# fp16 parts for the q, k, v and first FFN products, and a new order of the weight preparation, in a one-core fusion kernel

### What is the reference?

```python
h = clip(sum(abs(conv2x2(x))), 0, 1)             # 256 tokens of 256 per image
h = concatenate([h, txt], axis=1)                # S = 333
n = layernorm(h)
q, k, v = heads(n @ W_qkv.T + b_qkv)             # 16 heads of 16
probs = softmax(q @ k.T / 4 - slope[h] * abs(i - j))
h = h + (probs @ v) @ W_out.T + b_out
n = layernorm(h)
t1, s1 = ternary(w_fc)                           # -1, 0, 1 and a scale per row; 1024 x 256
r = maximum(n @ (t1 * s1).T + gate * (n @ v.T @ fast_b.T @ u.T), 0)
t2, s2 = ternary(w_proj)                         # 256 x 1024
h = h + (r * r) @ (t2 * s2).T
```

### What does the change do?

The four matrix pairs `wqkv`, `w1T`, `xT` and `x2T` become fp16 parts. The two weight pairs are multiplied by 64 first, and whoever takes the products out of PSUM divides by 64. The products of q, k and the first FFN layer get 333 columns instead of 334. `wo`, `o_normT`, `w2T` and `act_T` stay float32r. The biases and the gate come from DRAM, already repeated for all partitions, instead of through a broadcast of GpSimd. `wo` and `w_proj` are loaded later, and the second FFN layer's weights (scales, ternary rounding, transposes) are prepared in iteration 0 instead of -1. GpSimd adds the edges after the bias instead of before. ORDER is new, for all iterations.

```diff
+W_UNIT = 64.0
...
-    1: [0, "low_bv", 1, "otok3", "xt1", 2, "*scales1"],
-    2: [0, 1, "ont1", 2, "qk0"],
-    3: [0, 1, "proj0", "*tern0", 2, "*split"],
-    4: [0, 1, "qk1", "*high0", "proj1", "mt2", "*wo", 2, "*norm2"],
-    5: [0, "pv0", 1, 2, "*tern1", "qk2"],
-    6: [0, "qk3", "*tern2", "otok0", 1, "*normalize2", "low01", 2],
-    7: [0, "v01", 1, "*high1", 2, "*split", "x2t0", "x2t1", "*edges"],
-    8: [0, 1, "low23", "low45", 2, "pv1", "ffn0", "mt3"],
-    9: [0, 1, "*tern3", 2, "w1t0", "ffn1"],
-    10: [0, "ffn2", 1, "otok1", 2, "*square0", "ffn3", "low67", "*square2", "*scales2"],
-    11: [0, 1, "v2", "ffn4", "*round2", "*proj0", "ffn5", "*split", 2, "w1t1", "*square4"],
-    12: [0, "scale2", 1, "w1t2", "ffn6", 2, "ffn7", "*square6"],
-    13: [0, "mt0", 1, "*round6", "*proj1", 2, "*norm1", "w2t0", "pv2", "w2t1"],
-    14: [0, 1, 2, "ont0", "y0", "w1t3"],
-    15: [0, 1, "w2t2", 2, "*normalize1", "*split", "w2t3", "y1", "otok2"],
+    1: [0, 1, "otok3", "xt1", 2],
+    2: [0, "low_bv", 1, "ont1", "qk0", 2],
+    3: [0, 1, "*scales1", "proj0", "*split", 2],
+    4: [0, "qk1", "*tern0", "*high0", "*tern2", 1, "mt2", "proj1", 2, "*wo"],
+    5: [0, 1, "*norm2", "*tern1", "pv0", "qk2", 2],
+    6: [0, 1, "qk3", "*normalize2", "low01", 2, "*high1", "low23", "otok0", "v01"],
+    7: [0, 1, "x2t0", "*split", 2, "low45", "x2t1"],
+    8: [0, "*edges", 1, 2, "pv1", "ffn0", "mt3"],
+    9: [0, "w1t0", 1, 2, "ffn1"],
+    10: [0, 1, "ffn2", "*square0", "*tern3", "otok1", 2],
+    11: [0, "ffn3", "*scales2", "*square2", 1, "v2", "ffn4", "*round2", "*proj0", "scale2", "low67", "*split", 2],
+    12: [0, 1, "ffn5", "w1t1", "*square4", "ffn6", "*proj1", 2, "w1t2", "ffn7", "*square6"],
+    13: [0, 1, 2, "mt0", "*round6", "pv2", "*norm1", "w2t0"],
+    14: [0, "w1t3", 1, "w2t1", 2, "ont0", "y0", "w2t2"],
+    15: [0, 1, "*split", "w2t3", 2, "y1", "*normalize1", "otok2"],
...
                ffn="prev", y="prev")
@@ -80,14 +83,27 @@
 SQUARES = {"*square0": 0, "*square2": 2, "*square4": 4, "*square6": 6}
 PART_OF.update(pv3="prev", otok3="prev", ont1="prev", mt0="next", y2="late")
...
+LATER = "*scales2 *proj0 *proj1 scale2 w2t0 w2t1 w2t2 w2t3".split()
...
+            ("load", it < B - 2), ("weights", it == -1), ("second", it == 0))
...
-        def pair(name, shape):
-            return [sb(f"{name}_{part}", shape, F32R) for part in ("high", "low")]
-
-        wqkv = pair("wqkv", [P, NC, 3 * D])
+        def pair(name, shape, dt=F32R):
+            return [sb(f"{name}_{part}", shape, dt) for part in ("high", "low")]
+
+        wqkv = pair("wqkv", [P, NC, 3 * D], F16)
         wo = pair("wo", [P, NC, D])
-        w1T = pair("w1T", [P, NC, HID])
+        w1T = pair("w1T", [P, NC, HID], F16)
...
-        xT = pair("xT", [P, NC, SP3])
...
+        x2T = pair("x2T", [P, NC, SP3], F16)
...
-                sp.dma_start(bias_row[:, 0:D], bv).then_inc(qkv_loaded, 16)
-                sp.dma_start(bias_row[:, D:2 * D], bo).then_inc(qkv_loaded, 16)
-                sp.dma_start(bias_row[:, 2 * D:2 * D + 1], gate).then_inc(qkv_loaded, 16)
-                sp.dma_start(wo_raw, woT.rearrange("(c p) n -> p c n", p=P)).then_inc(qkv_loaded, 16)
+                sp.dma_start(bias_bc[:, :, :].rearrange("p a d -> p (a d)"), biases).then_inc(rows_loaded, 16)
...
                 sp.dma_start(w1_nat[:, :, :], w_fc.rearrange("(m p) d -> p m d", p=P)).then_inc(ffn_loaded, 16)
-                sp.dma_start(w2_nat[:, :, :], w_proj.rearrange("(c p) m -> p c m", p=P)).then_inc(ffn_loaded, 16)
+                sp.dma_start(wo_raw, woT.rearrange("(c p) n -> p c n", p=P)).then_inc(ffn_loaded, 16)
+                sp.dma_start(gate_bc[:, :], gate).then_inc(ffn_loaded, 16)
                 sp.dma_start(low_uT[0], uT[:, 0:HID // 2]).then_inc(ffn_loaded, 16)
                 sp.dma_start(low_uT[1], uT[:, HID // 2:HID]).then_inc(ffn_loaded, 16)
                 sp.dma_start(low_v, v).then_inc(ffn_loaded, 16)
                 sp.dma_start(low_bT, fast_bT).then_inc(ffn_loaded, 16)
+                sp.dma_start(w2_nat[:, :, :], w_proj.rearrange("(c p) m -> p c m", p=P)).then_inc(proj_loaded, 16)
 
...
-                if has("load", it):
-                    sum_edges(it + 2)
...
                 if has("load", it):
+                    sum_edges(it + 2)
...
-            pool.wait_ge(qkv_loaded, 16 * 7)
-            pool.partition_broadcast(bias_bc[:, :, :].rearrange("p a d -> p (a d)"), bias_row[:, 0:2 * D],
-                                     channels=P).then_inc(rows_ready, 1)
-            pool.partition_broadcast(gate_bc[:, :], bias_row[:, 2 * D:2 * D + 1], channels=P).then_inc(rows_ready, 1)
             pool.wait_ge(bounds_taken, 1)
             pool.tensor_tensor(root[:, :], ratio[:, :], mhalf[:, 0:NC], ALU.pow).then_inc(root_ready, 1)
-            pool.wait_ge(rows_ready, 2)
+            pool.wait_ge(rows_loaded, 16 * 6)
...
+                if isinstance(it, int) and it == -1:
+                    act.wait_ge(bias_scaled, 1)
...
-                                   ACT.Copy).then_inc(w1T_high, 1)
+                                   ACT.Copy, scale=W_UNIT).then_inc(w1T_high, 1)
...
-                    take(name, it, relu_T[:, n, :], func=ACT.Relu)
+                    take(name, it, relu_T[:, n, :], func=ACT.Relu, scale=1.0 / W_UNIT)
...
-            act.wait_ge(qkv_loaded, 16 * 7)
+            act.wait_ge(qkv_loaded, 16 * 3)
...
-                dve.tensor_tensor(bqk_sb[:, :], bqk_sb[:, :], qk_scale[:, :], ALU.mult).then_inc(bias_scaled, 1)
+                step(dve.tensor_tensor(bqk_sb[:, :], bqk_sb[:, :], qk_scale[:, :], ALU.mult))
+                dve.tensor_scalar(qk_scale[:, :], qk_scale[:, :], 1.0 / W_UNIT, None, ALU.mult).then_inc(bias_scaled, 1)
...
-                dve.tensor_tensor(parts[1][:, c, :], bank[k][:, 0:SP3], parts[0][:, c, :].bitcast(F32),
-                                  ALU.subtract).then_inc(drained[k], 1)
+                high_part = parts[0][:, c, :].bitcast(F32) if parts is o_normT else parts[0][:, c, :]
+                dve.tensor_tensor(parts[1][:, c, :], bank[k][:, 0:SP3], high_part, ALU.subtract).then_inc(drained[k], 1)
...
-                take(name, it, lambda ps: dve.tensor_tensor(
-                    v_next[:, t:t + n, :, 0:HD],
-                    ps[:, 0:n * D].rearrange("p (t h c) -> p t h c", t=n, h=H),
-                    bias_bc[:, 0, :].rearrange("p (t h c) -> p t h c", t=1, h=H).to_broadcast([P, n, H, HD]),
-                    ALU.add))
+                    dve.wait_ge(rows_loaded, 16 * 6)
+                take(name, it, lambda ps: dve.scalar_tensor_tensor(
+                    out=v_next[:, t:t + n, :, 0:HD],
+                    in0=ps[:, 0:n * D].rearrange("p (t h c) -> p t h c", t=n, h=H),
+                    scalar=1.0 / W_UNIT, in1=bias_bc[:, 0, :].rearrange("p (t h c) -> p t h c", t=1, h=H).to_broadcast([P, n, H, HD]),
+                    op0=ALU.mult, op1=ALU.add))
...
-                    take(name, it, lambda ps: dve.tensor_tensor(w1T[1][where], ps[:, :], w1T[0][where].bitcast(F32),
-                                                                ALU.subtract))
+                    take(name, it, lambda ps: dve.scalar_tensor_tensor(
+                        out=w1T[1][where], in0=ps[:, :], scalar=W_UNIT, in1=w1T[0][where], op0=ALU.mult, op1=ALU.subtract))
...
-                    take(name, it, lambda ps: dve.tensor_scalar(relu_T[:, n, :], ps[:, 0:S], 0.0, None, ALU.max))
+                    take(name, it, lambda ps: dve.tensor_scalar(relu_T[:, n, :], ps[:, 0:S], 0.0, 1.0 / W_UNIT,
+                                                                 ALU.max, ALU.mult))
...
-            dve.wait_ge(qkv_loaded, 16 * 7)
-            step(split(wqkv, wqkv_raw, everything))
+            dve.wait_ge(qkv_loaded, 16 * 3)
+            step(dve.tensor_scalar(wqkv[0][everything], wqkv_raw, W_UNIT, None, ALU.mult))
+            step(dve.scalar_tensor_tensor(out=wqkv[1][everything], in0=wqkv_raw, scalar=W_UNIT, in1=wqkv[0][everything],
+                                          op0=ALU.mult, op1=ALU.subtract))
...
-            pe.wait_ge(rows_loaded, 16 * 5)
...
+                if first and what == "exp" and isinstance(it, int) and it == 0:
+                    pe.wait_ge(rows_loaded, 16 * 6)
...
-                        ps[:, 0:SE], lambda a, c: wqkv[a][:, c, n * P:(n + 1) * P],
-                        lambda b, c: xT[b][:, c, 0:SE]))
+                        ps[:, 0:S], lambda a, c: wqkv[a][:, c, n * P:(n + 1) * P],
+                        lambda b, c: xT[b][:, c, 0:S]))
...
-                        ps[:, 0:SE], lambda a, c: w1T[a][:, c, n * P:(n + 1) * P],
-                        lambda b, c: x2T[b][:, c, 0:SE]))
+                        ps[:, 0:S], lambda a, c: w1T[a][:, c, n * P:(n + 1) * P],
+                        lambda b, c: x2T[b][:, c, 0:S]))
...
+        "biases_dram": np.tile(np.concatenate([a["L0_attn_b_qkv"][2 * D:], a["L0_attn_b_out"]]), (P, 1)),
```

(56 more changed lines are left out.)

### Where does the old version spend its time?

How to read it: one execution, slowest core, us unless ns; L and a number is a source line. 1 busy time by engine, 2 the same in 40 slices (tenths; PEclk the granted TensorE clock), 3 DMA queues, 4 the chain that set the end, 5 groups by cost and what they waited for, 6 DMA issues and landing times.

```text
span 1751.6 us, 53264 instructions
## 1 busy us (share of the span) xinstructions
PE 1599.0 (91%) x15622; PEld 1152.9 (66%) x15622; DVE 1322.9 (76%) x4840; ACT 1115.5 (64%) x2666; POOL 656.8 (37%) x523
## 2 busy tenths in 40 slices
PE   2688999999999999999999999999999999999985
PEld 1446667666666766767676666767666676676654
DVE  3867787778778777877787787788777877877742
ACT  1157666667666666766666667666666666667662
POOL 2223334434433444443334344333434433343222
PEclk9669999999999999999999999999999999999998
DMA  3112222112222121222212112221211222221100
GB/s 108 26 59 63 72 67 61 57 47 67 69 68 68 60 69 35 68 69 69 68 60 67 45 59 69 67 69 59 68 45 59 68 68 69 67 60 58 34 37 16
DMA packets 119746, 105.53 MB, mean 60 GB/s; under 512 B 29848, under 2 KB 110922, under 8 KB 119710
## 3 DMA queue, kind: packets, MB, share of 16 engines
q1 hardware_dynamic: 119710, 105.07, 19.5%
HBM read 22.88 MB, written 10.91 MB: 19 GB/s over the span
## 4 chain that ended last, share of the span: by engine, by line
PE 60%; SPq 14%; DVE 8%; issue 7%; DMA 4%; POOL 3%; ACT 3%; DVEq 0%; POOLq 0%; ACTq 0%
PE bank L1069 36%; SPq L421 13%; PE slot L1018 10%; PE bank L1042 7%; POOL act_T_low L512 3%; DMA q_aug<-max_rows 3%; DVE slot L819 2%; PE bank L1061 2%; PE bank L1079 2%; PE bank L1053 1%; PE slot L1023 1%; SPq L428 1%; DVE h_mid L911 1%; ACT qk L596 1%; DVE qk_parts L927 1%
## 5 line engine op out<-in xcount | busy, mean ns | idle before, releaser
L819 DVE CUSTOM_DVE_ANT_0 slot<-slot,dist 128x333 f32<-128x333 f32 (+1 forms) x1536 | 738.1, 528 | 118.6 <-PE slot L1018 103.6
L634 ACT ACTIVATE probsT<-slot 128x333 f32<-128x333 f32 (+1 forms) x1536 | 578.4, 441 | 141.3 <-PE slot L1023 139.7
L512 POOL TENSOR_TENSOR act_T_low<-relu_T,act_T_high 128x666 fp32r<-128x666 f32 x128 | 206.0, 1609 | 212.2 <-ACT relu_T L672 145.5
L1018 PE MATMUL slot<-q_aug,k_aug 62*128 62x333 f16 (+1 forms) x1536 | 243.8, 314 | 29.9 <-DMA q_aug<-max_rows 26.0
L1042 PE MATMUL bank<-probsT,v_sb 128*32 128x333 f32 (+1 forms) x3072 | 246.6, 454 | 11.5 <-DVE h_mid L915 6.0
L1018 PE MATMUL slot<-k_aug,q_aug 48*128 48x333 f16 (+1 forms) x1536 | 245.6, 316 | 9.1 <-DMA k_aug<-qk_parts 3.5
L819 DVE DVE_READ_ACCUMULATOR2_ANT row_max<- 128x1 f32 (+1 forms) x1536 | 214.1, 139 | 0.0
L1069 PE MATMUL bank<-w2T,act_T_high 128*128 128x256 f32 (+1 forms) x768 | 195.2, 292 | 17.0 <-POOL act_T_low L512 15.7
L1023 PEld LDWEIGHTS slot<-blocks 64*128 64x128 f16 (+1 forms) x3072 | 164.2, 102 | 39.4
L1069 PE MATMUL bank<-w2T,act_T_low 128*128 128x256 f32 (+1 forms) x768 | 186.5, 282 | 0.0
L1069 PE MATMUL bank<-x2T_high,w1T_high 128*128 128x334 f32 x512 | 182.6, 357 | 3.1 <-DVE x2T_low L811 1.3
(11 more groups left out here) (134 smaller groups left out, 3133.4 us busy)
## 6 DMA issues: line engine op xcount, KB each, us to landing
v_sb<-v_next SPq DMA_DIRECT2D x32, 768.0 KB, 3.7
q_aug<-qk_parts SPq DMA_DIRECT2D x768, 20.8 KB, 1.9
k_aug<-qk_parts SPq DMA_DIRECT2D x768, 20.8 KB, 1.9
h_old<-h_bias SPq DMA_DIRECT2D x32, 384.0 KB, 2.6
imgA<-x_dram SPq DMA_DIRECT2D x32, 256.0 KB, 2.8
out_dram<-x SPq DMA_DIRECT2D x32, 256.0 KB
imgB<-x_dram SPq DMA_DIRECT2D x32, 128.0 KB, 2.5
q_aug<-max_rows SPq DMA_DIRECT2D x256, 2.6 KB
```

The costliest lines, as they stand in the source:

```text
L512: pool.tensor_tensor(act_T[1][:, m:m + 2, :], relu_T[:, m:m + 2, :], act_T[0][:, m:m + 2, :].bitcast(F32), ALU.subtract).then_inc(squares_ ...
L634: last = act.activation(probsT[0:rows(t), h % RING, t, :], slot[k][0:rows(t), i, 0:S], ACT.Exp, scale=slope(h) / UNIT)
L819: last = dve.tensor_tensor_reduce(slot[k][0:rows(t), i, 0:S], slot[k][0:rows(t), i, 0:S], dist[0:rows(t), (2 - t) * P:(2 - t) * P + S], 1. ...
L1018: last = pe.matmul(slot[k][0:rows(t), a, 0:S], lhs, rhs, start=True, stop=(what == "max"))
```

### What were the times without the change?

| | before |
|---|---|
| median of the timed runs | 1755.03 us |
| the profiled execution's own time | 1753.38 us |
| its span | 1751.6 us |
| mean granted clock of TensorE | 0.977 |
| TensorE matmul, busy | 1599.0 us (91%), 15622 instructions |
| TensorE weight load, busy | 1152.9 us (66%) |
| VectorE, busy | 1322.9 us (76%), 4840 instructions |
| ScalarE, busy | 1115.5 us (64%), 2666 instructions |
| GpSimd, busy | 656.8 us (37%), 523 instructions |

### What did the forecast say?

TensorE, pacing the images at 50.3 us, was to lose some 15 us of work to fp16, leaving VectorE to bind at 44 to 45 us. 1755 - 180 (31 images) - 15 (preparation) = 1560 us, range 1490 to 1630.

### Faster or slower?

The changed kernel takes 1702.6 us (median of four runs, 1699.79 to 1704.7) against 1755.01 us; the ratio is 0.97 with a 95% interval of 0.9683 to 0.9717. The forecast was 1560 us, 1490 to 1630. So it is faster, but by 52 us and not by 195.

What follows compares the result with a forecast made beforehand.

Steps and rivals of the forecast that it cites:

- The direction: Whole kernel: the change makes it faster, chance 0.95; within 0.2% 0.01, slower 0.04.
- the term of the start: Preparation: without GpSimd broadcasts and with second FFN weights moved into the first image, 15 us less, part paid back there.
- The step that failed: Products for q, k, v and FFN's first layer: 90 per image fall from about 29 us to about 14 in fp16.
- the forecast's cautious case: TensorE's products: fp16 saves only half as much, TensorE still binds at about 41 us plus waits, time near 1580 us.
- VectorE then binds at 44 to 45 us an image: Steady images: TensorE falls to 33 us, VectorE's untouched 40 us plus gaps and bank waits give 44 to 45, from 50.3.
- The way to the other side that was named: TensorE, idle a quarter of each image, gets half the clock; 33 us become nearly 60, about 1850 us; slower 0.04.

### Why was the prediction wrong?

The forecast was 1560 us: 180 us less because fp16 would take 15 us of TensorE's work out of each image, until VectorE set the pace at 44 to 45 us, and 15 us less for a shorter preparation. Measured were 1702.6 us.

**The direction held, and so did the term of the start.** The preparation was to give 15 us, part of what it saves being paid back in the first image. The first image's load came 28.4 us earlier, 9.5 us of it went back in the first image, and 18.9 us were left. With the fp16 parts put back to float32r, the new start and order took 1724.2 us, 30.8 us less than before: by the traces 17.8 us at the start and 12.9 us in the images, the latter a gain of the new order for which the forecast had no term. fp16 gave the other 21.6 us of the 52, where 180 were forecast.

**The step that failed: what an fp16 product costs beside a float32r one.** The prediction said that the 90 products of an image take 29 us in float32r, at about 320 ns, and would take 14 in fp16, at 158. TensorE's busy time fell by (1599.0 - 1536.6) / 32 = 1.95 us an image, not 15; even the forecast's cautious case, in which fp16 saves half as much, had nearly four times too much. The two prices had been read in different ways. The mean of a product, 317 ns, runs from its start to its end, and TensorE starts the next one before that. The 158 ns were the busy time of the fp16 score products divided by their number, where two neighbours of one group overlap and the overlap is counted once. A float32r product's neighbours belong to other groups (high x high, high x low, low x high in turn), so there the same division gives the full 317 ns. Spacing must be compared with spacing. In the timeline before:

```profile
934.74 0.42 PE L1069 MATMUL bank<-x2T_high,w1T_high 128*128 128x334 f32 x1
935.00 0.31 PE L1069 MATMUL bank<-x2T_low,w1T_high 128*128 128x334 f32 x1
935.15 0.32 PE L1069 MATMUL bank<-x2T_high,w1T_low 128*128 128x334 f32 x1
935.30 0.32 PE L1069 MATMUL bank<-x2T_high,w1T_high 128*128 128x334 f32 x1
935.46 0.31 PE L1069 MATMUL bank<-x2T_low,w1T_high 128*128 128x334 f32 x1
```

and in that of the changed kernel:

```profile
949.87 0.32 PE L1086 MATMUL bank<-x2T_high,w1T_high 128*128 128x333 f16 x1 [0.85 <-DVE relu_T L933]
950.02 0.30 PE L1086 MATMUL bank<-x2T_low,w1T_high 128*128 128x333 f16 x1
950.17 0.30 PE L1086 MATMUL bank<-x2T_high,w1T_low 128*128 128x333 f16 x1
950.31 0.30 PE L1086 MATMUL bank<-x2T_high,w1T_high 128*128 128x333 f16 x1
950.45 0.30 PE L1086 MATMUL bank<-x2T_low,w1T_high 128*128 128x333 f16 x1
```

That is 0.153 us from start to start before and 0.143 after, and the first product of a bank was followed by the next after 0.26 us before and 0.15 now. The six products of a bank took 1.11 us in the chain before and 0.96 after. Twelve such banks and the 18 products for v, which started 0.117 us apart before and 0.109 after, make about 15.4 us an image in float32r and 13.5 in fp16. So float32r at this width was within 10% of fp16 once it streamed. A plain warning stood on the page before: the nine largest groups of TensorE's products alone add up to 1796 us, more than its 1599.0 us of busy time.

**More than half of even that was lost.** Between the kernel with float32r put back and the changed kernel, which have the same order, TensorE's busy time falls by (1595.2 - 1536.6) / 32 = 1.83 us an image, and an image becomes 50.08 - 49.39 = 0.69 us shorter. The new order puts the split of the row maxima right behind the rounding that sets GpSimd going, and a VectorE instruction on twelve numbers then lasts 1.58 us beside GpSimd's 1.60 us; TensorE waited 26.4 us over the run for the relu_T that came late (1.0 us before). With the split moved one place ahead of the rounding and nothing else touched, the kernel took 1664.7 us, and an image 48.13 us, 1.26 us less than in the changed kernel. The split lasts as long with float32r put back (518 ns on the mean, 190 once moved), and no run moves it there, so how much of the 1.26 us float32r would have won too is not shown.

**"VectorE then binds at 44 to 45 us an image" failed as well.** This was the forecast's limit once TensorE had less to do. With 60 of the 90 products left out of the changed kernel it took 1737.1 us, with TensorE 83% and VectorE 80% busy in mid-run. No engine's sum of work set the pace there, but the waits between the engines and the clock: at a mean granted clock of 0.94 in mid-run, the clock accounts for at most 3.1 us of the 51.2 us an image, and VectorE's held-up split for 1.3 (an estimate), which leaves more than 45.

**The way to the other side that was named did occur, in another arrangement.** The forecast's strongest counter-case was that TensorE, with less to do, is granted only half the clock and the kernel becomes slower. In the old order the fp16 parts alone took 1756.2 us, no gain: three waits close together, 1.7 us of idle time, brought the granted clock to 0.50 once in nearly every image. Six useless products per image, put into the third of these waits, made the same kernel take 1721.6 us. In the changed kernel the clock stayed at 1.00 from 115 us to 1620 us, so without filler products the new order is what lets fp16 pay: it gave nothing in the old order and 21.6 us (1724.2 to 1702.6) in the new one. The Trainium skill, "TensorE: Matmul & The Clock Gate", section "What's actually happening", says that the throttled clock is the default and activity releases it. By that rule, idle time put into the stream costs more than itself, and the traces agree: the 24 products behind the gap took 3.02 us with the granted clock at 0.50 for most of them, and 1.89 us at 1.00 in the kernel before.

In one line: the gain of 52 us is about 18 us of a shorter start, 13 us of the new order and 21.6 us of fp16, and the 143 us that stayed away were never there, since fp16 spared TensorE 2 us an image and not 15.

### What carries over to other kernels?

Price a matmul by the distance between starts in a full stream, and check that count times price stays within the engine's busy time; the mean length of one instruction counts the overlap with the next twice. When you average over a loop, leave out its first turn if work was moved into it. When TensorE gets less to do, look next for the places where its idle times come close together: they can cost its clock, and moving or filling one may be worth more than the work saved. After a reordering, look at VectorE's small instructions: one that usually is short, but ends together with a GpSimd instruction beside it, may be held by it, and a run that moves it in front of whatever sets GpSimd going tells.

### What did the runs show of the hardware?

- A float32r and an fp16 product of 128 x 128 by 333 or 334 columns start 0.153 and 0.143 us after the one ahead of them, at the granted clock of 1.00. Their weight loads differ more: 190 ns and 98 ns on the mean for 128 columns. The Trainium skill, "TensorE: Matmul & The Clock Gate", section "Weight-path perf modes — Fast Weight Load (FWL) and DoubleRow", gives about twice the speed for weights that aren't FP32; the trace agrees. Beside a stream of 333 columns most of that is hidden, as the starts differ by 0.010 us.
- A VectorE instruction with two inputs in SBUF, 128x12, took 170 ns alone and up to 1593 ns beside a GpSimd subtraction of 1.60 us. The Trainium skill, "SBUF — State Buffer", section "SBUF: two separate sides", calls the port pair that VectorE and GpSimd share "an exclusive lock, not a bandwidth split". The trace agrees: the instruction ended when GpSimd's did (at 948.52 and 948.49 us).
- Waits of 0.34, 0.47 and 0.87 us within 3 us, in an otherwise full stream, brought a granted clock of 0.50, from the third wait on. Waits of 0.16 and 0.87 us in the same place of the kernel before did not, nor did single waits of 0.85 to 0.88 us, further apart, in the changed kernel.
- Two kernels whose clock fell in nearly every image, one with the old order and one with 60 products fewer an image, both took 51.2 us from image to image in mid-run. The cause is open.
